# One transformer-like block on one core: how the fill of the pipeline is ordered, and two weight folds written as block-diagonal products

### What does this kernel compute?

```python
xn = layernorm(x)
y1 = attention_A(xn)              # 16 heads of 8, causal, biased q, k, v, projection Wm, bm
h  = xn + attention_B(rmsnorm(xn, w_ln1))   # 16 heads of 64: 32 from a 16-wide latent (Wkvb), 32 rotary
y2 = h + moe(rmsnorm(h, w_ln2))   # 8 experts, top 2, and one shared expert
out = x + y1 + y2
```

### What does the change do?

Five edits, all of them in the fill and in cycle -1:

1. The folds `wn` and `wvo` become 4 products each of contraction 128: four heads stand below one another on the partitions, and `WkvbT` is laid out as blocks on a diagonal, so 16 columns of a product still belong to one head. The staging tiles `raw`, `raw2`, `raw3` span 128 partitions; one copy of `WkvbT` (now in `BT`) serves both folds, so one load goes.
2. `stats(1)` follows `stats(0)` on DVE and POOL, `stats2(1)` stands ahead of `prep_xlo(0)`, and `prep_n(1)` follows `prep_r1(0)` on POOL.
3. `prep_n(0)` moves from POOL to DVE, with a semaphore for POOL's power.
4. `setup_stack(0)` opens DVE's and ACT's queues; `setup_stack(1)` ends their fill, ahead of cycle -1. `setup_values` moves ahead of `stats2(1)`.
5. Batch 0's reads of `scrA` become 24 DMAs: 12 for heads 0 to 7 with a semaphore of their own, then 12 for heads 8 to 15. Units 0 to 2 wait for the first 12 only.

```diff
+        d_a0 = sem("d_a0")
...
                 if br == 0:
-                    w.wait_ge(d_ar[b % 2], 192 * (b // 2 + 1))
+                    if b or u >= 3:
+                        w.wait_ge(d_ar[b % 2], 192 * (b // 2 + 1))
+                    else:
+                        w.wait_ge(d_a0, 192)
...
-                for h in range(H):
-                    t = mm(bk[:, 16 * h:16 * h + 16], raw[:, h, :], raw2[:, h, :], h == 0, h == H - 1)
+                for g in range(4):
+                    t = mm(bk[:, 64 * g:64 * g + 64], raw[:, g, :], raw2[:, g, :], g == 0, g == 3)
...
+            def prep_n(b):
+                c = slice(2 * (b % 6), 2 * (b % 6) + 2)
+                w.wait_ge(s_pw2, 1)
+                step(e.tensor_tensor(sm[:, 5, c], sm[:, 1, c], sm[:, 4, c], ALU.mult))
+                after()
+                for i in range(2):
+                    j = 2 * (b % 6) + i
+                    e.tensor_scalar(xn[b % 4][:, i, :], xs[:, j, :], sm[:, 6, j:j + 1], sm[:, 1, j:j + 1], ALU.subtract, ALU.mult)
+                    t = e.tensor_scalar(h1[:, i, :], xs[:, j, :], sm[:, 6, j:j + 1], sm[:, 5, j:j + 1], ALU.subtract, ALU.mult)
+                t.then_inc(s_xn, 1)
...
+            setup_stack(0)
             stats(0)
+            stats(1)
             stats2(0)
+            prep_n(0)
             setup_qk()
+            setup_values()
+            stats2(1)
             prep_xlo(0)
-            setup_stack(0)
             prep_a0(0)
             prep_a1(0)
             setup_a()
-            setup_values()
...
             prep_kk(0)
-            stats(1)
-            stats2(1)
+            setup_stack(1)
...
                         if k == 4:
-                            setup_stack(1)
                             setup_experts(0)
...
+            setup_stack(0)
             prep_x(0)
             prep_qk(0)
-            setup_stack(0)
             prep_nope(0)
             prep_rot(0)
+            setup_stack(1)
...
-                    if c == -1 and k == 4:
-                        setup_stack(1)
...
             stats(0)
             stats2(0)
-            prep_n(0)
+            stats(1)
+            stats2(1)
             e.memset(qsA[0][:], 0.0).then_inc(s_zq, 1)
             prep_r0(0)
             prep_r1(0)
+            prep_n(1)
             prep_rope(0, 0)
             prep_rope(0, 1)
             prep_rlo(0)
             e.memset(qsA[1][:], 0.0).then_inc(s_zq, 1)
-            stats(1)
-            stats2(1)
-            prep_n(1)
...
-                for q, dst, order in ((0, qsA[s], (0, 0, 0, 1, 1, 2)), (1, ksA[s], (0, 1, 2, 0, 1, 0))):
-                    for r, part in enumerate(order):
-                        e.dma_start(dst[8 * r:8 * r + 8, :, :], scrA[s][:, part, q, :].rearrange("(h d) t -> d h t", d=8)).then_inc(d_ar[s], 16)
+                for h, n, done in ((0, 16, d_ar[s]),) if b else ((0, 8, d_a0), (8, 8, d_ar[0])):
+                    for q, dst, order in ((0, qsA[s], (0, 0, 0, 1, 1, 2)), (1, ksA[s], (0, 1, 2, 0, 1, 0))):
+                        for r, part in enumerate(order):
+                            e.dma_start(dst[8 * r:8 * r + 8, h:h + n, :],
+                                        scrA[s][8 * h:8 * h + 8 * n, part, q, :].rearrange("(h d) t -> d h t", d=8)).then_inc(done, 16)
```

More of the change, by code:

```diff
@@ L145, in build @@
         s_rm, s_cc = sem("s_rm"), sem("s_cc")
-        s_st1, s_pw1, s_st2, s_xn, s_xt = (sem(n) for n in ("s_st1", "s_pw1", "s_st2", "s_xn", "s_xt"))
+        s_st1, s_pw1, s_st2, s_pw2, s_xn, s_xt = (sem(n) for n in ("s_st1", "s_pw1", "s_st2", "s_pw2", "s_xn", "s_xt"))
         s_pa0, s_ra, s_pa1, s_pa2 = (sem(n) for n in ("s_pa0", "s_ra", "s_pa1", "s_pa2"))
@@ L157, in build @@
         s_v, s_g = sem("s_v"), sem("s_g")
[L159 to L162, removed]
+        raw = hT[:, 0].rearrange("p (g c) -> p g c", g=4)
+        raw2 = BT[:, 0].rearrange("p (g r) -> p g r", g=4)
+        raw3 = PTs[:, 2, 0].rearrange("p (g c) -> p g c", g=4)
         selw = OT[1][0:16].rearrange("p (f m) -> p f m", f=4)
@@ L450, in setup_wvo @@
                 bk, f = claim(w, now, 1, "wv")
-                w.wait_ge(d_w[2], 64)
+                w.wait_ge(d_w[2], 48)
                 w.wait_ge(d_w[3], 192)
-                for h in range(H):
-                    t = mm(bk[:, 16 * h:16 * h + 16], raw3[:, h, :], raw2b[:, h, :], h == 0, h == H - 1)
+                for g in range(4):
+                    t = mm(bk[:, 64 * g:64 * g + 64], raw3[:, g, :], raw2[:, g, :], g == 0, g == 3)
                 t.then_inc(f, 1)
@@ L1219, in stats2 @@
                 w.wait_ge(s_st2, b + 1)
-                step(e.tensor_tensor(sm[:, 4, c], sm[:, 7, c], half[:, 0:2], ALU.pow))
+                t = e.tensor_tensor(sm[:, 4, c], sm[:, 7, c], half[:, 0:2], ALU.pow)
+                if b:
+                    step(t)
+                else:
+                    t.then_inc(s_pw2, 1)
             def prep_n(b):
@@ L1377, in _ @@
                      (th[1][:, 0:128], I["Wv"])),
-                    ((cs4[:], I["cs"]), (kcs[:], I["kcs"]), (selw, I["sel"]), (raw2b, I["WkvbT"])),
+                    ((cs4[:], I["cs"]), (kcs[:], I["kcs"]), (selw, I["sel"])),
                     ((raw3, I["WoN"]), (wmA[:], I["Wm"]), (crow[:], I["bm"].broadcast_to([128, 128])), (gw[:], I["Wgate"]),
@@ L1419, in layout @@
     wq = f[B + "Wq"].reshape(128, 16, 64)
-    a["WnT"] = wq[:, :, 0:32].transpose(2, 1, 0)
+    a["WnT"] = wq[:, :, 0:32].reshape(128, 4, 4, 32).transpose(2, 3, 1, 0).reshape(128, 4, 128)
     a["Wx"] = np.concatenate([wq[:, :, 32::2].reshape(128, 256), wq[:, :, 33::2].reshape(128, 256)], axis=1)
-    a["WkvbT"] = f[B + "Wkvb"].reshape(16, 16, 32).transpose(2, 1, 0)
-    a["WoN"] = f[B + "Wo"].reshape(16, 64, 128)[:, 0:32, :].transpose(1, 0, 2)
+    blocks = np.zeros((4, 32, 4, 4, 16), np.float32)
+    for j in range(4):
+        blocks[j, :, :, j, :] = f[B + "Wkvb"].reshape(16, 4, 4, 32)[:, :, j, :].transpose(2, 1, 0)
+    a["WkvbT"] = blocks.reshape(128, 4, 64)
+    a["WoN"] = f[B + "Wo"].reshape(4, 4, 64, 128)[:, :, 0:32, :].transpose(1, 2, 0, 3).reshape(128, 4, 128)
     kv = f[B + "Wkva"]
```

### What does the profiler show before the change?

The page is one execution under the profiler, slowest core; times in us unless marked ns, Lnnn a source line. Parts: engine busy times, 40 slices in busy tenths (PEclk is TensorE's granted clock), DMA queues, the critical chain, the costliest instruction groups (busy, mean ns, idle before and its releaser), DMA issues.

```text
span 1530.9 us, 36632 instructions
## 1 busy us (share of the span) xinstructions
PE 1434.0 (94%) x14742; PEld 1105.5 (72%) x14742; DVE 1154.5 (75%) x2351; ACT 1002.3 (65%) x1585; POOL 555.6 (36%) x551
## 2 busy tenths in 40 slices
PE   4689999999999999999999999999999999999985
PEld 3557777777777777777777777777777777777753
DVE  6667786887878687887868778786878878687613
ACT  2147766676677667676767667676766767676772
POOL 5233333443343344334333433433344343433012
PEclk9589999999999999999999999999999999999998
DMA  6556766546655654665666456656546566675200
GB/s 146 90 105 120 114 106 115 108 98 88 115 113 113 109 107 94 91 112 115 111 110 114 94 91 103 122 103 112 115 96 105 87 124 108 104 115 97 29 2 14
DMA packets 202617, 153.71 MB, mean 100 GB/s; under 512 B 32416, under 2 KB 197920, under 8 KB 202384
## 3 DMA queue, kind: packets, MB, share of 16 engines
q1 hardware_dynamic: 184016, 149.78, 54.7%
q10 hardware_dynamic: 18432, 1.58, 0.9%
HBM read 82.62 MB, written 67.11 MB: 98 GB/s over the span
## 4 chain that ended last, share of the span: by engine, by line
PE 69%; DVE 21%; ACT 4%; issue 4%; POOL 1%; DMA 0%; DVEq 0%; POOLq 0%; ACTq 0%
PE psm L211 21%; PE ps L211 21%; PE pse L211 12%; PE psv L211 9%; DVE R L691 8%; DVE rt L753 2%; PE ps L297 2%; DVE th L803 1%; DVE ks L680 1%; ACT pB L1033 1%; ACT PT L1047 1%; DVE ks L682 1%; PE ps L363 1%; ACT pse L1051 1%; DVE xs L623 1%
## 5 line engine op out<-in xcount | busy, mean ns | idle before, releaser
L691 DVE TRANSPOSE_TENSOR_REDUCE R<-psm 128x32 f32<-128x1024 f32 x384 | 478.4, 1246 | 170.2 <-PE psm L211 169.5
L1047 ACT ACTIVATE PT<-pse 128x1024 f32<-128x1024 f32 x384 | 392.5, 1022 | 242.9 <-PE pse L211 242.9
L1051 ACT ACTIVATE pse<-maskb 128x512 f32<-128x512 bf16 x510 | 285.4, 592 | 8.1
L211 PE MATMUL psm<-qsB,ks 96*128 96x512 f32 x768 | 226.4, 417 | 29.7 <-DVE R L691 29.6
L211 PE MATMUL pse<-qsB,ks 98*128 98x512 f32 x768 | 216.3, 403 | 6.9 <-issue 3.5
L1239 POOL TENSOR_TENSOR ts_<-ts_,pA 128x512 f32<-128x512 f32 x32 | 37.3, 1165 | 448.1 <-DVE pA L629 448.1
L211 PEld LDWEIGHTS psm<-qsB,ks 96*128 96x128 f32 x768 | 132.9, 191 | 68.7 <-DVE R L691 43.5
L211 PEld LDWEIGHTS pse<-qsB,ks 98*128 98x128 f32 x768 | 141.6, 189 | 43.3 <-issue 6.0
L1247 POOL TENSOR_TENSOR tc_<-tc_,ts_ 128x512 f32<-128x512 f32 x64 | 82.1, 1282 | 227.6 <-DVE ts_ L649 227.5
L211 PE MATMUL psm<-maskb,identb 128*128 128x512 bf16 x512 | 156.4, 387 | 0.0
L211 PE MATMUL pse<-qsA,ksA 98*128 98x128 bf16 x1536 | 127.8, 220 | 9.1 <-ACT pse L1051 7.6
(11 more groups left out here) (186 smaller groups left out, 2520.2 us busy)
## 6 DMA issues: line engine op xcount, KB each, us to landing
scrB<-pB SPq DMA_DIRECT2D x32, 1536.0 KB, 5.9
qsB<-scrB SPq DMA_DIRECT2D x384, 128.0 KB, 6.1
scrA<-pA SPq DMA_DIRECT2D x32, 384.0 KB, 2.6
qsA<-scrA SPq DMA_DIRECT2D x192, 64.0 KB
ksA<-scrA SPq DMA_DIRECT2D x192, 64.0 KB
xs<-in_x SPq DMA_DIRECT2D x16, 256.0 KB, 8.3
out<-zz SPq DMA_DIRECT2D x16, 256.0 KB, 3.6
qsA<-cA ACTq DMA_DIRECT2D x64, 8.0 KB, 2.5
```

Of the source, the lines that this page charges most:

```text
L211: return e.matmul(o, l, r, start=start, stop=stop, skip_group_check=True)
L691: e.tensor_reduce(red, MX[:].rearrange("p i (c q) -> p (i c) q", q=32), AX.X, ALU.max, apply_transpose=True).then_inc(s_mr, 1)
L1047: e.activation(PT[g % 4], EX[:], ACT.Exp, scale=(8.0 ** -0.5, 0.125)[br]).then_inc(s_pt, 1)
L1051: e.activation(EX[:, i].rearrange("p (h q) -> p h q", h=4), bc(maskb[:], 4), ACT.Copy).then_inc(s_sd, 1)
```

### How fast was the old version?

| | us |
|---|---|
| median of 3 runs | 1533.01 |
| lowest and highest of them | 1531.5 and 1533.08 |
| the profiled execution | 1532.75 |
| its span, first to last instruction | 1530.9 |

### Did it help?

Change in run time: -0.85%.

The changed kernel takes 1519.19 us (median of 4 runs, 1517.88 to 1522.89); the kernel before, 1533.05 (4 runs, 1531.5 to 1533.37). The ratio is 0.9915, 95% interval 0.9896 to 0.9935: 13.9 us less, where 16.0 were forecast. The profiled execution took 1518.36 us, its span is 1516.6, 14.3 shorter than before.

The account below looks back on a forecast made before the run. Bound: PE, busy through the steady cycles, so only their start, set by waits in the fill and cycle -1, can move. 1532.75 - 14 (up to branch B) - 2 (second fold) = 1516.7, so 1517.0 as median; range 1511 to 1525.

Parts of the forecast that it names:

- step 5: Reduction of cycle -1's step 5: without the second buffer's fill in step 4 it gains 5.5 us, in sum 14.5.
- Two chains at the first reduction: Data reads and DVE's own work both end near 39 us; shortening both gains 6.9 us, either alone about 0.3.
- (a): End of the fill: PE's first maximum waits 7.95 us for the last read of `ksA`, at 37.1.
- (b): Before the first reduction at 39.32: DVE is held by batch 1's statistics, one two-element operation lasting 5.77 us.
- Reads by bytes, not by DMA: Batch 0's half reads: time goes by bytes, heads 0 to 7 after some 9 us, the rest at about 37.
- the first rival: A half DMA costs as much as a whole one, 1.14 us: second half at 50, time 1530.5; chance 0.08.
- The two rivals on a DMA's fixed cost: Half DMAs cost as much as whole ones (1530.5 us, chance 0.08) or more (1539 at 1.5 us each, 0.04).
- The rival of 0.18: Fill, 18.8 to 22: POOL's norm of batch 1 blocks DVE's casts up to 3.2 us; 1519.8 us, chance 0.18.
- the sign that the prediction named: Casts of over a microsecond between 18 and 22 us would show POOL's norm blocking DVE.
- Second fold, 2.0 us: Second fold in cycle -1: it held DVE 1.53 us and a later unit about 0.5; blocks gain 2.0.
- Clock, "no change": PE's clock level in cycle -1: no change taken; all low loses 4.5 us, all high wins some 6.
- What is late next: First unit of branch B: half of `qsB` lands at 48.2 to 49.2, wanted at 48.2; gain there 13.5 to 14.5.

Follow-up runs that it names:

- the run that keeps PE busy: Changed kernel with three more 128x512 products, read by nothing, behind each maximum of cycle -1: 1512.85 us.
- The two executions of one version: Changed kernel with the second buffer's fills in idle stretches of DVE and ACT and POOL's first memset earlier: 1507.68 us singly, 1515.09 timed.
- The versions with a faster chain: Changed kernel with second-buffer fills in idle DVE and ACT stretches and POOL's first memset earlier: 1515.09 us; with three more products per cycle -1 step: 1513.87.
- the added products: Changed kernel with fills in idle stretches, POOL's first memset earlier, and three more unread products behind each maximum of cycle -1: 1513.87 us, ratio 0.9869.

### Why was the prediction right?

Right: the sign, the place, and the range (1511 to 1525); the size was 2 us too large. Its steps, with the gain forecast and measured against the kernel before:

| step | forecast, us | measured, us |
|---|---|---|
| split of the operands (12.53 before) | 1.5 | 2.0 |
| scratch write (19.60) | 0.8 | 1.3 |
| first reduction (39.32) | 6.9 | 6.5 |
| third reduction (46.67) | 9.0 | 8.2 |
| step 5 (61.45) | 14.5 | 13.9 |
| step 7 (76.06) | 15.5 to 16.5 | 16.4 |
| cycle 0's first (92.83) | 16 | 15.0 |
| the median | 16.0 | 13.9 |

- *Two chains at the first reduction.* "Neither (a) nor (b) alone would have given more than about 0.3": shown for the halves (0 gained); for the statistics it was 1.2, because the whole reads took 14.1 us in that run.
- *Reads by bytes, not by DMA.* The halves were quicker than bytes: heads 0 to 7 after 6.7 us (9 forecast), all after 10.8 (some 16). It gained nothing more, since DVE ended last. The prediction held SP's issuing to be off the path; at this pace it nearly is the pace: 24 issues fill the time from 20.68 to 29.85, and the last signal is at 31.5. (A slip without effect: by its own 36.4 + 23 p the first rival has half of `qsB` at 62.6, not 62.2, so 1530.9 and not 1530.5.) The two rivals on a DMA's fixed cost fall. The Trainium skill, "DMA: Bandwidth & Descriptors", section "Measured (HBM→SBUF, 128 partitions, SWDGE, issued from GpSimd)", advises batching, as transfers under 64 KB are bound by descriptors; here 24 reads of 32 KB on another queue were quicker in sum than 12 of 64 KB (10.8 against 13.5 us in the same kernel), and the measurement decides.
- *POOL's norm beside DVE's weights.* The rival of 0.18 falls. Its place in the changed kernel's timeline:

```profile
18.63 0.69 DVE L839 TENSOR_TENSOR wqx<-pB,wqx 128x512 fp32r<-128x512 f32 x1
18.75 1.32 POOL L1249 TENSOR_SCALAR xn<-xs,sm 128x128 f32<-128x128 f32 x1
...
20.68 0.38 DVE L837 CAST wqx<-OT 128x256 fp32r<-128x256 f32 x1
20.90 0.82 POOL L1249 TENSOR_SCALAR xn<-xs,sm 128x128 f32<-128x128 f32 x1
21.10 0.55 DVE L839 TENSOR_TENSOR wqx<-OT,wqx 128x256 fp32r<-128x256 f32 x1
```

  The rule of the Trainium skill that the prediction weighed ("SBUF — State Buffer", section "Who interferes with whom") would have held DVE's last operation here to the end of POOL's instruction. It started under it and ended (21.65) before it (21.72): 0.55 in place of 0.43 us, slowed and not stopped, so for this pair the trace does not agree. For the first pair it does, the other way round: DVE's operation of two SBUF inputs started first and ended at 19.32, with no loss (0.69, as in the kernel before), and POOL's took 1.32 in place of 0.80 us. For a memset it does as well: the cast of q and k stood until 14.94. The cast of 1.25 us that ends at 18.59 is not the sign that the prediction named: it took 1.26 in the kernel before too, and it stands behind POOL's last part of q and k (16.99 to 18.31), ahead of the norm.
- *Second fold, 2.0 us.* From the reduction of step 6 to that of step 7 2.5 us were gained (8.31 to 5.79), and the two waits of DVE that the prediction had added up, 1.53 and some 0.5 (0.56 in the trace), are gone. But the term has a condition that the prediction didn't see: the 7.00 us of the earlier trace rows are those of a PE at 0.50, and I took them as the fold's own price. At 0.88 the same 32 products took 4.12 and held nobody up. In the profiled execution of the changed kernel PE was at 1.00 there, so 16 products would have met the sum too; the blocks make it safe against the level. That the term came out near its forecast is in that part luck.
- *Clock, "no change".* This is the term of the sum that was mis-sized. From step 7 to cycle 0 the changed kernel loses 1.5 of the 16.4 us: its units 8 and 10 ran at the low level (from the reduction of step 7 to that of step 8 it took 4.28 us, 3.72 before; from step 9 to step 10 3.41, 2.54 before; from step 7 to cycle 0's first 18.23, 16.77 before). I had priced the level at -6 to +4.5 us for the range, and the run that keeps PE busy found 4.6. Behind cycle 0 the profiled execution loses 0.6 more (1438.7 us to the end, 1438.1 before); what is then missing to the 13.9 of the medians is scatter. The runs of the changed kernel scatter over 5 us; those of the kernel before over 1.9 here, but over 5.2 in seven later runs (1531.57 to 1536.8), so the scatter is not the change's own. The two executions of one version 5.4 us apart at cycle 0 show that a phase of the clock can make such a difference.
- *What is late next.* As forecast, the first unit of branch B was due when its reads had just come (48.1, unit at 48.84): DVE released it with 0.7 us to spare. The versions with a faster chain ran into it: PE waited 1.1 and 3.4 us, and 4.9 with the added products.

### What carries over to other kernels?

Where two chains end at the same place, an edit to one of them alone shows little or nothing: halves -0.9, statistics 2.2, both 8.9 us. Look for the second chain in the same rows before an edit is given up, and look at what its engine does in that time (here a two-element operation that took 5.8 us behind two instructions of the neighbour, the second a memset). Place fills and memsets by the rows of idle time of the engine that does them, not where their buffer is needed; and in a stretch where PE waits often, a duration holds for the clock level at which it was read: the longer fold cost 2.5 us at the low level and nothing at the high one, and a single run at either would have said only half of that.

### What did the runs show of the hardware?

- Twelve reads of 64 KB from scratch, eight rows of partitions each, took 13.5 to 15.2 us; 24 of 32 KB took 10.1 to 10.8 when 12 in a row stayed within eight heads, and 13.1 when they alternated.
- 32 products with 32 x 128 weights and 16 columns took 7.00 us at a granted clock of 0.50 and 4.12 at a mean of 0.88; eight with 128 x 128 weights and 64 columns 1.81 at 0.50 and 1.00 at 1.00.
- A DVE cast of 0.43 us took 1.40 behind POOL's memset. A DVE operation with two SBUF inputs that started under POOL's scaling of 128 x 128 was only slowed, from 0.43 to 0.55; that scaling took 1.32 in place of 0.80 where it started under such an operation of DVE.
